# Routing logits gathered in one PSUM bank, upper bits by a 16-bit copy, first index list in two column halves

## The edit

Four things are altered. The order and the banks of the first block are another arrangement of the same steps. At the end of the first block the logits of the first 15 images are put into one PSUM bank by a product with the identity, and the last image's are added there by a product with `w_all`, whose last eight columns are the router's weights; the maximum over them and its two small products now stand at the end of the first block. The upper and lower halves of the probability's bits are read as 16-bit numbers. The first list is built in two halves of its columns, which are summed in two halves of a bank's rows.

```diff
@@ ORDER_TEXT, "pe" (other engines and BANK_TEXT likewise)
-P1.1@2 P1.7@2 DEN@1 V@2 DEN_T@1 OT.0@1 OT.1@1 NM@2 M_TR.1 M_TR.3 M_TR.2 M_TR.0 A_K@3 P2.0@2
...
+P2.1@1 P2.6@1 M_HIDK.1 M_HIDK.0 M_HIDE.1 M_HIDE.0 M_KQ P2.3@1 P2.5@1 M_ROW@-1 M_E.0 M_E.1
...
@@ "pool"
-SUM.0@2 STACK.3@3 M_RSTD2 STACK.2@3 STACK.0@3 STACK.1@3 SUM.2@2 SUM.1@2 SUM.3@2 M_HRES@1
-M_RSTD@2
+STACK.2@1 STACK.0@1 SUM.2 STACK.1@1 SUM.1 SUM.3 M_HRES@-1 M_RSTD STACK.3@2 SUM.0@1 M_RSTD2@-1
@@ store_h of the last image (SP); the same loads leave store_row and m_lg_copy
+                    for j in range(NC):
+                        sp.dma_start(lgs[0:(B - 1) * E, j * P:(j + 1) * P],
+                                     lg_d[0:B - 1, j, 0:E, :]).then_inc(lgs_in, 16)
@@ m_row, m_lg of the last image (PE)
+                    nc.tensor.matmul(s_ps[0][:, 0, :], ident[:, :], lgs[:, :],
+                                     start=True, stop=False)
...
+                    nc.tensor.matmul(s_ps[0][:, 0, :], w_all[:, :], rowT[:, :],
+                                     start=False, stop=True).then_inc(all_lg, 1)
@@ end of the first block (DVE, with two small products on PE)
+            dve.wait_ge(all_lg, 1)
+            nc.vector.tensor_reduce(rmax[:, :], s_ps[0][:, 0, :], AX.X, ALU.max)\
+                .then_inc(max_st, 1)
...
+            nc.vector.tensor_copy(nmx8[:, :], t_ps[1][:, 8:8 + E]).then_inc(max_st, 1)
@@ select_act
-            nc.scalar.copy(col_b[:, :], tok_col[:, :]).then_inc(col_ok, 1)
-            act.wait_ge(sel_st, 5)
-            nc.scalar.activation(prob[:, :], lgs[:, :], ACT.Exp, bias=nmx[:, :],
+            act.wait_ge(max_st, 4)
+            nc.scalar.activation(prob[:, :], s_ps[0][:, 0, :], ACT.Exp, bias=nmx[:, :],
@@ select_dve
-            step(nc.vector.tensor_scalar(high_i[:, :], bits, 16, None, ALU.arith_shift_right))
-            step(nc.vector.tensor_copy(high[:, :], high_i[:, :]))
+            halves = prob[:, :].bitcast(U16).rearrange("p (n two) -> p two n", two=2)
+            step(nc.vector.tensor_copy(high[:, :], halves[:, 1, :]))
@@ select_pe
+            keep_warm(4)
             for i in range(N_STEPS):
-                keep_warm(2 if i < 2 else 3)
+                keep_warm(2 if i < 3 else 3)
...
-            list_sums(pe, 0)
+            first_sums(pe)
@@ new functions
+        def first_hots(dve):
+            dve.wait_ge(col_ok, 1)
+            e, = GROUPS[0]
+            for half, at in enumerate(HALVES):
+                nc.vector.tensor_tensor(hot_lo[0][:, 0, :, at], iota[:, 0:LO, at], ...
+                nc.vector.tensor_tensor(hot_hi[0][:, 0, :, at], iota[:, :, at], ...
+                dve.wait_ge(first_ok, 3 * half + 1)
+                nc.vector.tensor_tensor(hot_tok[0][:, 0, 1, :, at], hot_lo[0][:, 0, :, at], ...
+        def first_sums(pe):
+            for half, at in enumerate(HALVES):
+                pe.wait_ge(first_ok, 3 * half + 3)
+                pe.wait_ge(first_p_ok, half + 1)
+                for c in range(at.start, at.stop):
+                    r = slice(c % 2 * HI, c % 2 * HI + HI)
+                    last = nc.tensor.matmul(list_bank[0][r, 0:2 * LO], hot_hi[0][:, 0, :, c], ...
+                        start=c < 2, stop=c >= CB - 2)
+        def first_out(dve):
+            nc.vector.tensor_copy(idx_odd[:, :], list_bank[0][HI:2 * HI, 0:2 * LO])
+            nc.vector.tensor_tensor(idx_sum[:, :], list_bank[0][0:HI, 0:2 * LO], idx_odd[:, :],
+                                    ALU.add)
...
```

More of the change, by code:

```diff
@@ L27 @@
 I32 = mybir.dt.int32
+U16 = mybir.dt.uint16
 ALU = mybir.AluOpType
@@ L60 @@
     "pe": """
-P1.1@2 P1.7@2 DEN@1 V@2 DEN_T@1 OT.0@1 OT.1@1 NM@2 M_TR.1 M_TR.3 M_TR.2 M_TR.0 A_K@3 P2.0@2
-P2.2@2 M_PV M_XNT@1 P2.1@2 P2.6@2 A_Q@3 M_HIDK.0@1 M_HIDK.1@1 M_HIDE.0@1 M_HIDE.1@1 M_KQ@1
-P2.3@2 P2.4@2 M_ROW M_E.1@1 M_E.0@1 M_LG P2.5@2 P1.6@3 M_LGT M_S1.0@1 P2.7@2 P1.0@3 M_S1.1@1
-P1.2@3 P1.5@3 PV.0@2 P1.3@3 P1.4@3 PV.1@2
+P2.1@1 P2.6@1 M_HIDK.1 M_HIDK.0 M_HIDE.1 M_HIDE.0 M_KQ P2.3@1 P2.5@1 M_ROW@-1 M_E.0 M_E.1
+M_LG@-1 P1.6@2 P2.4@1 M_LGT@-1 M_S1.0 P2.7@1 P1.0@2 M_S1.1 P1.2@2 P1.5@2 PV.0@1 P1.3@2 P1.4@2
+PV.1@1 P1.1@2 P1.7@2 M_TR.3 V@2 DEN@1 M_TR.0 OT.0@1 DEN_T@1 NM@2 OT.1@1 M_TR.2 M_TR.1 A_K@3
+P2.0@2 P2.2@2 M_PV M_XNT@1 A_Q@3
 """,
     "act": """
[L67 to L70, removed]
+EXP.7 M_EXP.2@-1 M_EXP.1@-1 M_EXP.3@-1 M_EXP.0@-1 PV_CP.0 PV_CP.1 M_TR_CP.3@-1 V_CP.0@1 V_CP.1@1
+DEN_CP M_TR_CP.0@-1 NM_CP@1 M_TR_CP.2@-1 M_TR_CP.1@-1 PART1.3@2 PART1.2@2 PART2.3@2 EXP.0@1
+EXP.2@1 PART2.2@2 M_XNT_CP PART1.0@2 PART1.1@2 EXP.6@1 M_HIDK_R.1 M_HIDK_R.0 EXP.1@1 M_HIDE_R.1
+M_HIDE_R.0 PART2.0@2 EXP.3@1 M_ROW_CP@-1 EXP.5@1 M_LG_CP@-1 PART2.1@2 EXP.4@1
 """,
     "dve": """
-MAX.6@2 M_LGT_CP@-1 M_MAX.2 MAX.0@2 M_MAX.1 MAX.2@2 MAX.5@2 M_MAX.3 MAX.3@2 MAX.4@2 M_MAX.0
-MAX.1@2 MAX.7@2 SPLIT@2 RDEN@1 NORM.0@1 NORM.1@1 ADD.0@1 ADD.1@1 M_STAT@1 REST.3@3 REST.2@3
-M_XN@1 M_H2 M_STAT2 REST.0@3 REST.1@3 M_XN2 M_KT@1 M_QT@1 M_E_B.1@1 M_E_B.0@1
+M_STAT2@-1 REST.0@2 REST.1@2 M_XN2@-1 M_KT M_QT M_E_B.0 M_E_B.1 MAX.6@2 M_LGT_CP@-1 M_MAX.2
+MAX.0@2 M_MAX.1 M_MAX.3 MAX.2@2 MAX.5@2 M_MAX.0 MAX.3@2 MAX.4@2 MAX.1@2 MAX.7@2 SPLIT@2 RDEN@1
+NORM.0@1 NORM.1@1 ADD.0@1 ADD.1@1 M_STAT@1 REST.3@3 REST.2@3 M_XN@1 M_H2
 """,
     "pool": """
-SUM.0@2 STACK.3@3 M_RSTD2 STACK.2@3 STACK.0@3 STACK.1@3 SUM.2@2 SUM.1@2 SUM.3@2 M_HRES@1
-M_RSTD@2
+STACK.2@1 STACK.0@1 SUM.2 STACK.1@1 SUM.1 SUM.3 M_HRES@-1 M_RSTD STACK.3@2 SUM.0@1 M_RSTD2@-1
 """,
     "sp": """
-STORE_H@-2 STORE_ROW@-2 LOAD_X@3 AUG@2
+STORE_H@-2 STORE_ROW@-2 AUG@1 LOAD_X@3
 """,
@@ L87 @@
 BANK_TEXT = """
[L88 to L91, removed]
+A_K=3,2 A_Q=2,1 DEN=1 DEN_T=3 M_E.0=2 M_E.1=3 M_HIDE.0=3 M_HIDE.1=2 M_HIDK.0=0 M_HIDK.1=3 M_KQ=1
+M_LG=0 M_LGT=0 M_PV=0 M_ROW=0 M_S1.0=1,2 M_S1.1=3,0 M_TR.0=2 M_TR.1=1 M_TR.2=0 M_TR.3=3 M_XNT=3
+NM=1 OT.0=0 OT.1=2 P1.0=5 P1.1=4 P1.2=4 P1.3=4 P1.4=5 P1.5=5 P1.6=4 P1.7=5 P2.0=4 P2.1=5 P2.2=5
+P2.3=4 P2.4=5 P2.5=5 P2.6=4 P2.7=4 PV.0=2 PV.1=0 V=2,0
 """
@@ L184, in build @@
         lgs = sb("lgs", [P, L], keep=True)
+        w_all = sb("w_all", [P, P], keep=True)
+        one_row = sb("one_row", [1, P], keep=True)
+        rmax = sb("rmax", [P, 1], keep=True)
+        gmax = sb("gmax", [1, E], keep=True)
+        nrow = sb("nrow", [1, P], keep=True)
+        nmx = sb("nmx", [P, 1], keep=True)
         identb = sb("identb", [P, P], BF16)
@@ L313, in build @@
         lgT_out = sem("lgT_out")
+        w_all_ok = sem("w_all_ok")
         sel_in = sem("sel_in")
-        N_SEL = 16 * 15
-        SP_LGS = 2
+        lgs_in = sem("lgs_in")
+        all_lg = sem("all_lg")
+        max_st = sem("max_st")
+        max_pe = sem("max_pe")
+        N_SEL = 16 * 7
         all_offsets = [off for steps in ORDERS.values() for _, _, off in steps]
@@ L538, in store_h @@
             def store_h(m, k):
+                if isinstance(m, int) and m == B - 1:
+                    sp.wait_ge(lgT_out, 16 * (B - 1))
+                    sp.wait_ge(pool_const, 4)
+                    for j in range(NC):
+                        sp.dma_start(lgs[0:(B - 1) * E, j * P:(j + 1) * P],
+                                     lg_d[0:B - 1, j, 0:E, :]).then_inc(lgs_in, 16)
                 sp.wait_ge(h2_ok, after("M_H2", m) * NC)
@@ L544, in store_row @@
             def store_row(m, k):
[L545 to L556, removed]
                 sp.wait_ge(xn2_ok, after("M_XN2", m) * NC)
@@ L562, in store_row @@
                 sp.dma_start(dst, row[:, :, :]).then_inc(row_out, 16)
-                if final:
+                if isinstance(m, int) and m == B - 1:
                     return
@@ L577, in _ @@
             nc.gpsimd.memset(ones32[:, :], 1.0).then_inc(pool_const, 1)
+            nc.gpsimd.memset(one_row[:, :], 1.0).then_inc(pool_const, 1)
+            nc.gpsimd.memset(lgs[:, :], 0.0).then_inc(pool_const, 1)
+            nc.gpsimd.memset(w_all[:, :], 0.0).then_inc(w_all_ok, 1)
+            pool.wait_ge(mlp_in, N_MLP)
+            pool.wait_ge(w_all_ok, 1)
+            nc.gpsimd.tensor_copy(w_all[:, (B - 1) * E:B * E], w_r[:, 0:E]).then_inc(w_all_ok, 1)
             def own_wait():
@@ L767, in m_lg_copy @@
                     .then_inc(lgT_ok, 1)
[L768 to L772, removed]
             nc.scalar.activation(warm[:, :], ones32[:, 0:1], ACT.Identity).then_inc(act_const, 1)
             run_all(act, "act", {
-                "M_EXP": m_exp, "PV_CP": pv_copy, "DEN_CP": den_copy, "V_CP": v_copy,
-                "NM_CP": nm_copy, "M_TR_CP": m_tr_copy, "PART1": part, "EXP": exp,
+                "EXP": exp, "M_EXP": m_exp, "PV_CP": pv_copy, "M_TR_CP": m_tr_copy,
+                "V_CP": v_copy, "DEN_CP": den_copy, "NM_CP": nm_copy, "PART1": part,
                 "PART2": part2_cast, "M_XNT_CP": m_xnt_copy, "M_HIDK_R": m_hidk_relu,
@@ L953, in _ @@
             run_all(dve, "dve", {
[L954 to L957, removed]
+                "M_STAT2": m_stat2, "REST": rest_sub, "M_XN2": m_xn2, "M_KT": m_kT,
```

(125 more changed lines are left out.)

## The computation

```python
# x: 16 images of 512 tokens, 64 channels, 2 signals
h = two-signal attention(x)                  # 4 heads of 512 x 512 scores per image
h = h + attention(layernorm(h))              # hidden layer 256, keys and queries of 64
x_flat = layernorm(h) flattened              # 8192 tokens x 128
probs = softmax(x_flat @ Wr, axis=0)         # over all tokens, for each of 8 experts
vals, idx = top_k(probs.T, 1024)             # the 1024 best tokens of each expert
y = gelu(x_flat[idx] @ W1 + b1) @ W2 + b2    # per expert
out = h + scatter_add(idx, vals * y)
```

## Baseline

| what | value |
|---|---|
| median of the timed runs | 884.11 us |
| profiled execution, own time | 882.6 us |
| its span in the trace | 880.8 us |
| mean granted TensorE clock | 0.938 |
| busy share of the span: PE, DVE, ACT, POOL | 88%, 62%, 54%, 57% |
| PE busy from 300 to 400 us | 99.36 of 100 us |
| PE busy from 560 to 600 us | 29.77 of 40 us |
| PE busy from 604 to 614 us | 6.50 of 10 us |

### Its profile

The page is one execution under the profiler, slowest core; times in us unless marked ns, Lnnn a source line. Parts: engine busy times, 40 slices in busy tenths (PEclk is TensorE's granted clock), DMA queues, the critical chain, the costliest instruction groups (busy, mean ns, idle before and its releaser), DMA issues.

```text
span 880.8 us, 14659 instructions
## 1 busy us (share of the span) xinstructions
PE 774.9 (88%) x4550; PEld 454.4 (52%) x4550; DVE 549.3 (62%) x1278; ACT 478.8 (54%) x788; POOL 506.0 (57%) x343
## 2 busy tenths in 40 slices
PE   3579999999999999999999999875779999998742
PEld 0233644545545536536545455553567877775531
DVE  4366888788778888888887886445884551322110
ACT  3636857758668668668578575442312443252230
POOL 2447458467466575584584683600005787887885
PEclk9999999999999999999999999995995888899867
DMA  2010110200101101101101101001001333445333
GB/s 52 12 33 1 61 45 24 69 14 29 41 4 39 41 0 40 40 0 40 40 0 40 40 2 41 17 28 38 0 2 38 68 62 50 70 69 98 40 40 27
DMA packets 48415, 30.67 MB, mean 35 GB/s; under 512 B 10348, under 2 KB 43884, under 8 KB 48236
## 3 DMA queue, kind: packets, MB, share of 16 engines
q1 hardware_dynamic: 37068, 21.37, 8.6%
q0 software_dynamic: 11264, 8.66, 7.3%
q10 hardware_dynamic: 32, 0.01, 0.0%
HBM read 15.98 MB, written 13.83 MB: 34 GB/s over the span
## 4 chain that ended last, share of the span: by engine, by line
PE 66%; POOL 10%; DVE 9%; issue 8%; DMA 3%; ACT 2%; POOLq 0%; SPq 0%; DVEq 0%; ACTq 0%
PE mmisc L1114 13%; POOL out L1630 7%; PE tmisc L1183 6%; PE mmisc L1133 5%; PE mmisc L1043 3%; PE scores L1072 3%; PE mmisc L966 3%; DVE nmax L801 3%; PE tmisc L1145 3%; PE scores L1754 3%; PE scores L1089 3%; PE tmisc L1764 3%; PE tmisc L966 3%; POOL g_sb L1622 2%; PE mmisc L1346 2%
## 5 line engine op out<-in xcount | busy, mean ns | idle before, releaser
L801 DVE TENSOR_REDUCE nmax<-scores 128x2 f32<-128x1024 f32 x128 | 151.6, 1218 | 50.1 <-PE scores L1072 50.1
L615 POOL TENSOR_TENSOR p_sum<-p_sum,pT 128x1024 f32<-128x1024 f32 x64 | 150.0, 2356 | 5.7 <-POOL p_sum L615 5.5
L708 ACT ACTIVATE pT<-scores 128x1024 f32<-128x1024 f32 x128 | 129.5, 1029 | 13.8 <-PE scores L1089 13.6
L623 POOL TENSOR_TENSOR rstd<-var,half_m 128x4 f32<-128x4 f32 x32 | 32.6, 1018 | 162.4 <-DVE var L858 162.4
L1114 PE MATMUL mmisc<-pT,v_sb 128*64 128x512 f32 x512 | 118.2, 605 | 1.0 <-issue 1.0
L1630 POOL DMA_INDIRECT out<-y,idx x64 | 103.5, 1617 | 24.1 <-issue 21.2
L1622 POOL DMA_INDIRECT g_sb<-table_scratch,idx x64 | 63.1, 986 | 80.5 <-DVE idx L1366 61.6
L606 POOL TENSOR_TENSOR p_sum<-pT 128x1024 f32<-128x1024 f32 x32 | 75.6, 2362 | 53.6 <-ACT pT L708 53.5
L1678 ACT ACTIVATE hT<-scores,b 128x512 f32<-128x512 f32 x64 | 43.3, 687 | 98.6 <-PE scores L1754 98.6
L1764 PE MATMUL tmisc<-w,hT 128*128 128x128 f32 x512 | 65.3, 289 | 13.9 <-ACT hT L1678 13.9
L1764 PEld LDWEIGHTS tmisc<-w,hT 128*128 128x128 f32 x512 | 62.3, 202 | 18.6 <-ACT hT L1678 18.6
(11 more groups left out here) (186 smaller groups left out, 1542.3 us busy)
## 6 DMA issues: line engine op xcount, KB each, us to landing
table_scratch<-row SPq DMA_DIRECT2D x16, 272.0 KB, 2.5
xT<-in_x SPq DMA_DIRECT2D x16, 256.0 KB, 2.6
w<-in_w SPq DMA_DIRECT2D x16, 256.0 KB, 3.1
out<-h SPq DMA_DIRECT2D x16, 256.0 KB, 2.2
iota_sb<-in_iota SPq DMA_DIRECT2D x1, 1024.0 KB
g_sb<-table_scratch,idx POOLq DMA_INDIRECT x64, 2.5
out<-y,idx POOLq DMA_INDIRECT x64, 3.3
logits_scratch<-lgT SPq DMA_DIRECT2D x15, 64.0 KB, 2.1
```

The source lines that it names most:

```text
L615: nc.gpsimd.tensor_tensor(p_sum[:, 2 * p:2 * p + 2, :], p_sum[:, 2 * p:2 * p + 2, :], pT[:, kc, 2 * p:2 * p + 2, :], ALU.add).then_inc(sum ...
L708: nc.scalar.activation(pT[:, kc, 2 * p:2 * p + 2, :], s_ps[BANKS["P2", k][0] - 4][:, :, :], ACT.Exp, scale=SC_T).then_inc(p_ok, 1)
L801: nc.vector.tensor_reduce(nmax[:, at:at + 2], s_ps[BANKS["P1", k][0] - 4][:, :, :], AX.X, ALU.max, negate=True).then_inc(max_ok, 1)
```

## Measured

Slower: a run takes 1.9% more time than it did.

| | before | after |
|---|---|---|
| median of the timed runs | 883.98 us (4 runs, 883.65 to 885.54) | 900.63 us (4 runs, 900.43 to 901.22) |
| ratio, 95% interval | | 1.0191 (1.0172 to 1.0211) |
| profiled execution, its span | 882.6, 880.8 us | 900.7, 898.9 us |
| last image's normalised row copied (`rowT`) | 599.29 us | 614.99 us |
| from there to the first count of the search | 10.26 us | 9.51 us |

What follows compares the result with a forecast made beforehand. The prediction took TensorE to bound the first block and a serial path to bound the rest from 600 us on. Terms 0.5 + 0.45 + 0.7 + 0.2, about 1.9 us, gave 882.2 us; range 878.2 to 885.6 us.

Steps and rivals of the forecast that it cites:

- another order of the same steps: First block: as TensorE is busy throughout, reordering can gain almost nothing and lose a little; it got no term in the sum.
- TensorE bounds the first block: Middle of the first block: TensorE is busy 99.36 of 100 us, so it is the bound there.
- GpSimd's sum ahead of STACK.1: First block, strongest way to the other side: a TensorE stall of 0.25 us for each of 16 images, 4 us, 886.2 us.
- The logits in one bank: End of first block: a product replaces DMAs ahead of the row maximum; level, 0 to 1 us gained, 0.5 in the sum.
- the wide product: End of first block: the product of 512 columns takes 0.86 us at full clock, about 1.7 us at clock 0.50.
- the change of block: Between the row maximum and the exponential: about 0.9 us that no longer hides behind a DMA.
- The clock did not stay high there: Change of block: if TensorE's clock stays high through it, some 4 us more are gained.
- The 16-bit copy: Serial path after the first block: one of two conversions of 0.43 us falls away, 0.45 us gained with its gap.
- The idle products: Start of the search: fewer in its third step, four new ones ahead of its first; net gain 0.7 us.
- the 2.5 us and the 2 us named for it: Search: some 2.5 us back from two instead of three idle products and earlier clock restart; about 2 us delay of first sum.
- The first list in halves: Token lists: sums start 0.7 us earlier, but the second list still waits for VectorE's hot columns; 0.2 us gained.
- All but the order together: End of first block and after: logits 0.5, conversion 0.45, idle products 0.7, list halves 0.2; about 1.9 us gained.

## Looking back

### Why the prediction was wrong

The prediction gave 882.2 us, 1.9 us faster; the change took 900.63 us, 16.65 us slower. The main cause is the new order and banks of the first block, a part of the change that the title does not name: with both put back and everything else kept the kernel took 882.69 us, 0.9984 of the time before (0.9969 to 0.9999). The step that failed is the first, that another order of the same steps "can gain almost nothing there and lose a little", which put 0 into the sum; by the runs this term is a loss of 17.9 us (900.63 against 882.69 us).

- **TensorE bounds the first block: right, but no argument that an order is harmless.** It was busy 99.36 of 100 us. That says that nothing can be gained; it also says that no slack is left, so that each stall adds to the time once for every image. After, the period of an image is 35.08 us instead of 34.00 us, and the last image's row is 15.7 us later. The prediction named this side, but at 0.25 us for an image, through GpSimd's sum ahead of STACK.1, and the 886.2 us that it gave for it lay outside its own range.
- **What the order does.** It turns the denominators late, so that TensorE needs a bank that VectorE's division has not yet freed: it waits 0.41 us, and the way from the first attention's scores to the product with `w_stack` is 0.65 us longer, this wait included (6.39 against 5.74 us). It lets GpSimd's STACK.3 run beside VectorE's normalisation, whose pieces take 565 ns instead of 340, and the product that turns them starts 0.30 us later. These two are 0.95 of the 1.08 us in the image that was compared. With the order and the banks of that stretch put back the kernel took 895.61 us. Then the DMA of the row maxima was the late one, issued behind three stores 1.39 us after its data were ready; with the sync engine's order put back as well the kernel took 890.00 us, with a period of 34.41 us.
- **No single place holds the loss.** One turn moved out of the way of the first wait gave 899.39 us, the old order of the denominators without the old banks 903.11 us; with SUM.0 alone put back ahead of STACK.3 on GpSimd it was 904.42 us. Each time the wait that the edit was aimed at went, and another product waited for the next supplier. With the stretch and the sync engine's order put back, 890.00 us, some 7 us of the loss are left against the old order whole (882.69 us; 8.9 us by the ratios to the kernel before timed beside each). In its trace the turn of the normalised tokens still starts 0.38 us late, out of 0.41 us that an image takes longer, which fits STACK.3 beside the normalisation. But no run took this part away: with SUM.0 ahead of STACK.3 on top the turn is in time, the hidden layer's product waits instead, and the kernel took 892.41 us.
- **The logits in one bank: level, as said.** With the old order the exponential starts 7.96 us after the copy of `rowT` instead of 8.22 us. Inside, two sizes were off and nearly cancelled, which is luck: the wide product took 2.05 us instead of 1.7, and the change of block 0.44 us, from the start of VectorE's last copy to GpSimd's first work, instead of 0.9. The clock did not stay high there: 0.50 was granted from 616 to 620 us in the kernel after.
- **The 16-bit copy: right.** With the old order it is from the exponential to the first candidate 1.35 us instead of 1.84 us; 0.45 us were forecast.
- **The idle products: wrong sign.** 0.7 us of gain were forecast, though the 2.5 us and the 2 us named for it leave 0.5; with the old order the search's first four steps take 11.28 us instead of 10.44 us. The first sum stands 2.08 us behind its counts, about as forecast, but of the 2.5 us that steps 2 to 4 were to give back 0.8 us came: the slow products seen before (2.77 us for three) overlapped the counting, and the four steps with them took only 1.0 us more than four ordinary ones of 2.37 us.
- **The first list in halves: right on what limits it.** With the old order its sums start 2.87 us after the places instead of 3.62 us, and its 64 products take 4.77 us; the second list waits for VectorE's hot columns all the same, and the way from the places to the first expert is 21.52 us instead of 21.55 us; 0.2 us were forecast.
- **All but the order together: level.** Forecast at some 1.9 us of gain, it gained nothing that the traces show: from the copy of `rowT` to the first expert's rows it is 75.69 us with the old order and 75.63 us before.

On the stall beside GpSimd the trace agrees with the Trainium skill: "SBUF — State Buffer", section "Who interferes with whom", says that VectorE and GpSimd share one pair of ports as an exclusive lock, that `tensor_scalar` is among the operations that can take it, and that the second to come is held up until the first has finished. Here, in the middle of the block, the one of four pieces that starts within 0.01 us of STACK.3 took up to 1,257 ns while STACK.3 took 1.16 us, and with STACK.3 moved the mean of a piece was 340 ns again. Which of the two came first is not shown: the record of the piece that is held up starts 0.01 us earlier. On the first list, "TensorEngine Tiling (Array Packing)", "Key Properties", of the Trainium skill says that different tiles can load weights and multiply in parallel. The trace agrees: with the old order the first ten pairs of products, one in each half of the rows, start within 0.01 us of each other, 0.14 to 0.16 us behind the pair before. In the kernel before, 64 products of the same shape start 0.11 us apart throughout, while the granted clock was 0.92 and then 0.50, so that the clock does not explain the 4.77 us.

### What to carry to other kernels

On an engine that is busy 99% of a steady loop, price an order by following, for each bank and each DMA, how long before its next use it is freed or issued: in the kernel before, two turns of other data between the denominators and the first bank that the division frees were that margin, and without it a stall of 0.41 us comes back with every image. An order of several engines is one thing with its banks: the new order with one stretch of the old one gave 903 us where the whole old order with its banks gave 883. When one wait is taken out and the period stays, look for the next supplier before calling the cause found, and compare the distances from start to start of the same products in both kernels: here they showed what the list of waits left out.

### What the runs showed of the hardware

- A small DMA can be late by what its engine issues ahead of it: with three stores ahead, 0.34 to 0.39 us busy each and 0.5 to 0.75 us from start to start, the DMA of the row maxima went out 1.39 us after its data were ready; issued ahead of them, it went out 0.09 us after.
- TensorE's listed waits and its busy time show only a part of what an image takes longer. Over 150 to 520 us of the kernel after the list has 7.8 us, some 0.7 us an image out of 1.08. The 32 products ahead of the turn of the normalised tokens count as busy for 3.84 us in both kernels; the turn starts 3.67 us behind their start before and 3.97 us after, so that of 0.30 us lost 0.13 us is idle.
- An idle product of 256 columns takes about 0.9 us at the granted clock of 0.50 and 0.5 us at 1.00: in the kernel after the six ahead of the first sum took 5.49 us at 0.50, and three in a later step 1.54 us at 1.00.
